# Layer norms in halves: statistics, root and reciprocal per half, one subtract-and-multiply per tile, and activation tables loaded one stage earlier

## The chip, the cores and the metric

The kernel runs on the 8 cores of one Trainium2 chip, each core with its own program data and no exchange between the cores. The metric is the device time of the slowest core, in microseconds (us). The median of three runs before the change is 1772.71 us.

## The reference

The reference is an audio tower of four layers over a tensor of four sequences of 750 positions and 64 channels. What matters here is how often a layer norm stands between two steps:

```
h = tok(x)
h = h + L0_attn(_layernorm(h))        # linear relu attention
h = h + L0_ffn(_layernorm(h))         # router, top 2 of 8 experts, gelu
h = h + L1_attn(_layernorm(h))        # tanh phases, sin, gates, its own norm inside
h = h + L1_ffn(_layernorm(h))         # heads, two norms over 16 channels
h = h + L2_attn(_layernorm(h))        # softmax attention
h = h + L2_ffn(_layernorm(h))         # product keys
h = h + L3_attn(_layernorm(h))        # 4 inner layers, two norms each, exp and gelu
h = h + L3_ffn(_layernorm(h))         # two RMS norms, router, silu
def _layernorm(x, axis=-1, eps=1e-05):
    m = mean(x); v = var(x)
    return (x - m) / sqrt(v + eps)
```

## The kernel before

Positions lie on partitions, in tiles of P = 124 positions by 64 channels. The first part of the program works on two sequences at a time (`nt` = 12 tiles), twice (b = 0 and 1); the second part on the core's own sequence (`nt` = NT = 6 tiles). The program is a long series of blocks. At the end of a block all engines meet, so a block lasts as long as its last engine, and the next one starts about a microsecond later. Order within an engine is the order in the code; between engines semaphores tell how far the other is.

`norm` (L467) is one such block. VectorE (DVE) takes the statistics of each tile (`bn_stats`, L498), forms mean and variance of each (`bn_aggr`, L501), adds eps to all variances (L503), subtracts the means in two halves (L507) while ScalarE (ACT) takes one square root over all tiles (L551), inverts (L510) and multiplies in two halves (L513). TensorE (PE) meanwhile issues matmuls of zeros (`keep`, L452 to L455; one is reckoned at 0.107 us), which keep its clock up, and then turns each tile as soon as `normed` counts it (L574; with `parts` a second matmul per tile, L576). The transposed tiles go from PSUM to SBUF in banks of four tiles: even banks by ACT (L557), odd banks by DVE (L540), or with `parts` all by ACT (L561) and then DVE (L544). Products (`jobs`, L642, taken out of PSUM at L654 and L657) follow in the same block. The number of zero matmuls is a constant of the code, 40 for 12 tiles and 23 for 6.

The form with statistics by tile is used 23 times: ten times with 12 tiles (two of them with `parts`, in `first_mixture`) and 13 times with 6 tiles, of which eight stand in the four inner layers (`inner_layer`) and two are not transposed (`inner_transformer`, `last_part`). Four more norms (over 16 channels, and the two RMS norms) use other code.

ACT holds one set of functions at a time. `tables` (L446) loads the set of a function if it is not the one loaded last in the program; the code takes sqrt, exp (which serves tanh too), sin, gelu and silu for different sets. Before, a load stands at the start of the block that needs it: sqrt at the head of a norm (L549), exp at the head of a softmax (`softmax_steps`, L1039; `softmax_block`, with `keep` of a set time), of an attention or of the inner layer's middle block (L2632), gelu or silu at the head of a mixture (`gated_mixture` L1798, `mixture` L1682). `route` (L1056) is a softmax over 8 experts, the choice of two, and three or one banks of turned gates; its PE part is `keep(3.9 + 0.26 nt)` ahead of the transposes (L1098).

Of the kernel before, what the change touches and what calls it, by code (L numbers as in the profile page):

```python
# [28 lines left out]
F32 = mybir.dt.float32  # L29
# [94 lines left out]
def constants():  # L124
# [20 lines left out]
        "half_pi": np.full((128, 1), np.pi / 2, np.float32),  # L145
        "experts": _rows(np.arange(8, dtype=np.float32)),
# [9 lines left out]
def layout(i):  # L156
# [81 lines left out]
    part_of = lambda k: ("late" if k in LATE else "first" if k in ("ident", "two_eyes", "later", "half_pi") else "phases" if k == "phases" else  # L238
# [116 lines left out]
class Tower:  # L355
# [111 lines left out]
    def norm(self, src, dst, groups, width, eps, center=True, gamma=None, beta=None, loads=None, turned=None, jobs=None, nt=None,  # L467
             parts=None, behind=None):
# [8 lines left out]
        scaled = gamma is not None or beta is not None  # L477
        banks = [(b, 4 * P * b, min(4, nt - 4 * b) * P) for b in range((nt + 3) // 4)]
        evens, odds = banks[0::2], banks[1::2]
        if by_tile:  # L480
            idle = 0.7 + 0.3 * nt + (0.1 * nt if gamma is not None else 0) + (0.1 * nt if beta is not None else 0)
        else:
            idle = 5.3 if center else 1.5 + 0.27 * nt
        flat = dst.rearrange("p g w -> p (g w)")
        with self.block() as block:
# [2568 lines left out]
```

## Time and profile before

| | |
|---|---|
| median of 3 runs | 1772.71 us |
| lowest and highest run | 1770.74 and 1780.06 us |
| span of the profiled execution, slowest core (core 4) | 1778.3 us |
| spans of the 8 cores | 1758.8 to 1778.3 us |
| table loads on ACT | 47 |
| zero matmuls (L455) | 2191 |

The profiled execution has no time of its own beside its span. A row of the timeline gives the start in us from the start of the span, the time from the start of the first to the end of the last instruction of a run of like ones, the engine, the line, the operation, output and input, their shapes and the count; in brackets stands the idle time before it and what ended it. Instructions of one engine overlap, so a run of twelve is shorter than twelve times one.

### The profile page before, as it was taken

The numbers are of one execution on the slowest core, as the hardware profiler recorded it, in microseconds if no ns is written. First come the engines' busy times: TensorE is split into PE (matmuls) and PEld (weight loads), VectorE is DVE, ScalarE is ACT, GpSimd is POOL, SyncE is SP. The second block draws the span as 40 slices with busy tenths as digits, with TensorE's granted clock in tenths as the row PEclk, the third lists the DMA queues.
The fourth block names the chain that finished last, engine by engine and source line by source line (L and its number), as shares of the span: only waits on it lengthen the run. The fifth ranks groups of instructions, "written<-read, shape, count | busy, mean of one in ns | idle before, by whom it ended". The sixth has DMA issues, their size and how long they took to land. (4 is left out here: it accounts for less than half of the span.)

```text
span 1778.3 us, 31448 instructions; the slowest of 8 cores (1758.8 to 1778.3 us)
## 1 busy us (share of the span) xinstructions
PE 1567.4 (88%) x8578; PEld 1108.1 (62%) x8578; DVE 1041.9 (59%) x3289; ACT 762.6 (43%) x1501; POOL 96.9 (5%) x301
## 2 busy tenths in 40 slices
PE   7889998899995889978399989999998999778887
PEld 4657667676674655476266656666665666656655
DVE  6557734455435644244778758866875665444534
ACT  3245542245521344413355546654654664333232
POOL 2100000100011000000300001100100000000200
PEclk9989999999988987789799989998999999998998
DMA  6300000000005000000021110112111000100000
GB/s 167 87 1 1 1 1 1 1 1 1 1 1 184 1 2 1 1 1 1 1 53 48 48 35 20 49 48 53 48 48 23 14 1 1 66 13 12 1 1 3
DMA packets 14719, 46.44 MB, mean 26 GB/s; under 512 B 2616, under 2 KB 7480, under 8 KB 13016
## 3 DMA queue, kind: packets, MB, share of 16 engines
q1 hardware_dynamic: 14552, 44.44, 8.3%
q8 instruction: 78, 1.28, 0.3%
q14 instruction: 89, 0.73, 0.1%
HBM read 38.14 MB, written 0.10 MB: 22 GB/s over the span
## 5 line engine op out<-in xcount | busy, mean ns | idle before, releaser
L2501 PE MATMUL psum<-hidden,tables 128*128 128x372 f32 x1024 | 409.3, 483 | 1.2 <-DVE hidden L2541 1.2
L455 PE MATMUL psum<-nothing_bf,ident_bf 124*124 124x248 bf16 x2191 | 290.7, 294 | 73.9 <-PEq L440 53.7
L455 PEld LDWEIGHTS psum<-nothing_bf,ident_bf 124*124 124x124 bf16 x2191 | 266.4, 150 | 92.3 <-issue 89.7
L2541 DVE SCALAR_TENSOR_TENSOR hidden<-psum,hidden 128x372 f32<-128x372 f32 x512 | 272.3, 542 | 87.6 <-ACT hidden L2511 83.2
L2511 ACT ACTIVATE hidden<-psum 128x372 f32<-128x372 f32 x512 | 245.2, 481 | 182.6 <-PE psum L2486 167.6
L2486 PE MATMUL psum<-score_parts,pair_of_keys 128*128 128x372 f32 x512 | 314.0, 618 | 2.7 <-PEq L440 2.7
L2501 PEld LDWEIGHTS psum<-hidden,tables 128*128 128x128 f32 x1024 | 185.9, 192 | 67.0 <-issue 8.0
L2486 PEld LDWEIGHTS psum<-score_parts,pair_of_keys 128*128 128x128 f32 x512 | 99.3, 194 | 64.6 <-issue 5.6
L449 ACT ACT_TABLE_LOAD x47 | 60.3, 1283 | 100.3 <-PEq L440 100.2
L1824 DVE TENSOR_TENSOR expert_hidden<-expert_hidden,psum 128x372 f32<-128x372 f32 x144 | 72.1, 541 | 35.4 <-ACT expert_hidden L1810 35.4
L1810 ACT ACTIVATE expert_hidden<-psum,weights_sequences 128x372 f32<-128x372 f32 x144 | 72.4, 570 | 44.6 <-PE psum L1754 44.6
L1328 DVE TENSOR_REDUCE block_maxima<-psum 124x4 f32<-124x496 f32 x96 | 54.0, 605 | 35.0 <-PE psum L1229 21.5
L815 DVE TENSOR_REDUCE neg_max_of_part<-psum 124x1 f32<-124x744 f32 (+4 forms) x66 | 42.8, 649 | 52.4 <-PE psum L739 45.9
L1754 PE MATMUL psum<-token_parts,mixture_weight_parts 128*128 128x372 f32 x288 | 70.1, 345 | 2.1 <-PEq L440 2.0
L890 ACT ACTIVATE probs<-psum,neg_max_of_part 124x744 f32<-124x744 f32 (+4 forms) x66 | 43.1, 654 | 47.0 <-DVE neg_max_of_part L816 40.7
L1754 PEld LDWEIGHTS psum<-token_parts,mixture_weight_parts 128*128 128x128 f32 x288 | 48.5, 188 | 21.6 <-issue 21.6
L1772 PE MATMUL psum<-expert_hidden,weights_sequences 128*64 128x372 f32 x288 | 53.8, 490 | 0.5 <-DVE expert_hidden L1824 0.5
L1226 PE MATMUL psum<-head_keys,head_queries 128*124 128x496 f32 (+3 forms) x128 | 46.7, 421 | 7.1 <-DMA head_queries<-zero_rows 4.6
L882 ACT ACTIVATE probs_t_of_part<-psum 124x496 f32<-124x496 f32 (+1 forms) x66 | 32.6, 494 | 44.8 <-PE psum L750 44.8
L1240 PE MATMUL psum<-head_queries,head_keys 128*124 128x496 f32 x84 | 45.9, 569 | 3.6 <-DMA head_queries<-maxima_turned 1.4
L991 POOL TENSOR_TENSOR probs_t_of_part<-probs_t_of_part,weights_shared 124x124 f32<-124x124 f32 x48 | 23.4, 493 | 391.5 <-ACT probs_t_of_part L917 375.3
L2199 POOL TENSOR_TENSOR pair_candidates<-best_of_side 124x32 f32<-124x32 f32 (+4 forms) x120 | 21.8, 216 | 415.6 <-DVE best_of_side L2164 415.6
(552 smaller groups left out, 2431.5 us busy)
## 6 DMA issues: line engine op xcount, KB each, us to landing
tables<-in_tables SPq DMA_DIRECT2D x8, 2048.0 KB, 8.2
windows<-in_x SPq DMA_DIRECT2D x12, 504.0 KB
score_parts<-score_parts SPq DMA_DIRECT2D x64, 93.0 KB, 2.2
layer_weights<-in_layers SPq DMA_DIRECT2D x5, 480.0 KB, 4.3
tables<-in_pack_late SPq DMA_DIRECT2D x1, 1872.0 KB, 7.9
weights_own<-in_pack_own SPq DMA_DIRECT2D x1, 1692.0 KB, 10.4
expert_hidden<-in_mixture SPq DMA_DIRECT2D x1, 1152.0 KB, 13.7
key_head_weights<-in_head_weights SPq DMA_DIRECT2D x4, 288.0 KB, 7.0
```

The costliest lines, as they stand in the source:

```text
L449: act.preload_act_table(func)
L455: pe.matmul(self.bank(bank)[0:P, 0:2 * P], self.identb[:, :], self.still[:, :], start=True, stop=True)
L1226: last = pe.matmul(B[0:P, c:c + m * P], QS(n, a)[:, tile(t)], KS(n)[:, P * k:P * (k + m)], start=True, stop=not diagonal)
L1328: dve.tensor_reduce(BM(n)[:, a, 4 * h:4 * h + size[h]], B[0:P, 0:size[h] * P].rearrange("p (b c) -> p b c", c=P), AX.X, ALU.max).then_inc( ...
L1754: last = pe.matmul(U(n), wt, src[:, cols(h)], start=(k == 0), stop=(k == 1))
L1772: pe.matmul(O(h)[D * c:D * c + D], out_w(e, c), G(n), start=(e == 0 and c == 1), stop=(e == experts - 1), skip_group_check=True).then_inc( ...
L1810: act.activation(G(n), U(n), ACT.Gelu, bias=hidden_bias(e, c)).then_inc(s["hidden_act"], 1)
L1824: dve.tensor_tensor(G(n), G(n), B(n // 2), ALU.mult).then_inc(s["hidden_used"], 1)
L2486: pe.matmul(Z(n), self.PICK[:, 128 * (c % 8):128 * (c % 8) + 128], self.SPLIT[:, u, c // 8, 0:width(u)], start=True, stop=True).then_inc(s ...
L2501: pe.matmul(KV(u), self.TABLES[u // 2][:, 128 * c:128 * c + 128], PK(m), start=(c == 0), stop=(c == NC - 1)).then_inc(s["pv_ready"], 1)
L2511: act.activation(E(n), Z(n), ACT.Exp).then_inc(s["exp_ready"], 1)
L2541: dve.scalar_tensor_tensor(PK(n), Z(n), 0.0, E(n), ALU.is_gt, ALU.mult).then_inc(s["picked"], 1)
```

## The change

`norm` with statistics by tile works in two halves of the tiles. DVE takes the statistics of the first half (with 12 tiles of two more, `second` = 8), aggregates the first half, takes the rest, aggregates it. Eps comes in as the bias of ACT's square root, which reads the variances where `bn_aggr` left them and is issued once per half. Per half DVE inverts and then issues one `tensor_scalar` per tile, (x - mean) * (1 / std), with both scalars read from SBUF; each counts one tile in `normed`. The zero matmuls of these norms become 23 (12 tiles), 14 (6 tiles) and 7 (6 tiles, not turned). A norm and a `route` are told which table the next stages need and load it behind their own square root or exp; the sine blocks load exp behind the sines.

```diff
-            idle = 0.7 + 0.3 * nt + ...
+            idle = 2.5 if nt > NT else 1.6
...
-                    for t in range(nt):
-                        last = dve.bn_stats(self.BN[:, t, :], src[:, t, :])
-                    link(last)
-                    for t in range(nt):
-                        last = dve.bn_aggr(self.MEANVAR[:, t, :], self.BN[:, t, :])
-                    link(last)
-                    dve.tensor_scalar(stat.unsqueeze(2), self.MEANVAR[:, :, 1:2], eps, None, ALU.add).then_inc(s["var_ready"], 1)
-
-                    halves = [(0, (nt + 1) // 2), ((nt + 1) // 2, nt)]
-                    for a, e in halves:
-                        dve.tensor_tensor(dst[:, a:e], src[:, a:e], self.MEANVAR[:, a:e, 0:1].broadcast_to((P, e - a, width)), ALU.subtract)\
-                           .then_inc(s["centred"], 1)
-                    dve.wait_ge(s["std_ready"], 1)
-                    link(dve.reciprocal(stat, stat))
-                    for i, (a, e) in enumerate(halves):
+                    def statistics(a, e):
+                        for t in range(a, e):
+                            last = dve.bn_stats(self.BN[:, t, :], src[:, t, :])
+                        last.then_inc(s["sum_ready"], 1)
+
+                    def mean_and_variance(a, e):
+                        for t in range(a, e):
+                            last = dve.bn_aggr(self.MEANVAR[:, t, :], self.BN[:, t, :])
+                        last.then_inc(s["var_ready"], 1)
+
+                    def invert(a, e):
+                        dve.reciprocal(stat[:, a:e], stat[:, a:e]).then_inc(s["centred"], 1)
+
+                    def scale(a, e):
+                        for t in range(a, e):
+                            dve.tensor_scalar(dst[:, t, :], src[:, t, :], self.MEANVAR[:, t, 0:1], stat[:, t:t + 1], ALU.subtract, ALU.mult)\
+                               .then_inc(s["normed"], 1)
+
+                    second = half + (nt - half) // 3 if nt > NT else nt
+                    statistics(0, half)
+                    statistics(half, second)
+                    dve.wait_ge(s["sum_ready"], 1)
+                    mean_and_variance(0, half)
+                    if second < nt:
+                        statistics(second, nt)
+                    dve.wait_ge(s["sum_ready"], 3 if second < nt else 2)
+                    mean_and_variance(half, nt)
+                    for i, (a, e) in enumerate(((0, half), (half, nt))):
+                        dve.wait_ge(s["std_ready"], i + 1)
+                        invert(a, e)
                         dve.wait_ge(s["centred"], i + 1)
-                        last = dve.tensor_tensor(dst[:, a:e], dst[:, a:e], stat[:, a:e].unsqueeze(2).broadcast_to((P, e - a, width)), ALU.mult)
-                        last.then_inc(s["sum_even"] if scaled else s["normed"], e - a)
-                    if scaled:
-                        dve.wait_ge(s["sum_even"], nt)
+                        scale(a, e)
...
                 self.tables(act, ACT.Sqrt)
-                act.wait_ge(s["var_ready"], 1)
-                act.activation(stat, stat, ACT.Sqrt).then_inc(s["std_ready"], 1)
-                if any(ACT.Tanh in job for job in jobs or ()):
-                    self.tables(act, ACT.Exp)
+                if by_tile:
+                    for i, (a, e) in enumerate(((0, half), (half, nt))):
+                        act.wait_ge(s["var_ready"], i + 1)
+                        act.activation(stat[:, a:e].unsqueeze(2), self.MEANVAR[:, a:e, 1:2], ACT.Sqrt, bias=self.w("eps")[0:P]).then_inc(s["std_ready"], 1)
+                else:
+                    act.wait_ge(s["var_ready"], 1)
+                    act.activation(stat, stat, ACT.Sqrt).then_inc(s["std_ready"], 1)
+                if table is not None:
+                    self.tables(act, table)
...
-    def route(self, probs, eps):
+    def route(self, probs, eps, table):
...
             @block.scalar
             def _(act):
+                self.tables(act, table)
                 for b, at, w in banks:
```

`table` is exp in the norms of `first_mixture` (b = 1; for b = 0 exp is loaded behind the phase sines of that block), `memory`, `head_inputs`, the second norm over 16 channels, `plain_attention`, `product_keys`, the first norm of an inner layer and both RMS norms; gelu in the second norm of an inner layer. `route` loads gelu, at the end of the kernel silu. The block of `memory` with the sines loads exp behind them. In the norm of `memory` the exp load stood in the norm before, too. The pack of weights loaded first gets one more column, `eps`.

## Rows read from the trace of the kernel before

**Rows 1.** The page's head.

```profile
span 1778.3 us, 31448 instructions; the slowest of 8 cores (1758.8 to 1778.3 us)
```

**Rows 2.** Spans and mean granted TensorE clock of two cores.

```profile
core 2: 1758.8 us, clock 0.947
...
core 4: 1778.3 us, clock 0.930
```

**Rows 3.** Groups by line: busy us, mean ns, then idle before and releasers.

```profile
L449 ACT ACT_TABLE_LOAD x47 | 60.3, 1283 | 100.3 <-PEq L440 100.2
...
L498 DVE BATCH_NORM_STATS2 tile_statistics_of_part<-first_h 124x6 f32<-124x64 f32 x48 | 6.5, 213 | 2.9 <-PEq L440 2.9
```

**Rows 4.** Timeline of the norm of 12 tiles in `memory`, b = 0.

```profile
213.76 1.62 DVE L498 BATCH_NORM_STATS2 tile_statistics_of_part<-first_h 124x6 f32<-124x64 f32 x12 [0.40 <-PEq L440]
...
215.48 0.91 DVE L501 BATCH_NORM_AGGREGATE mean_variance_of_part<-tile_statistics_of_part 124x2 f32<-124x6 f32 x12
216.49 0.17 DVE L503 TENSOR_SCALAR stat_of_part<-mean_variance_of_part 124x12 f32<-124x12 f32 x1
...
216.76 0.21 ACT L551 ACTIVATE stat_of_part<-stat_of_part 124x12 f32<-124x12 f32 x1 [1.75 <-DVE stat_of_part L503]
216.99 1.28 ACT L449 ACT_TABLE_LOAD   x1
217.51 0.22 DVE L510 RECIPROCAL stat_of_part<-stat_of_part 124x12 f32<-124x12 f32 x1
217.91 1.03 DVE L513 TENSOR_TENSOR xn_of_part<-xn_of_part,stat_of_part 124x384 f32<-124x384 f32 x2 [0.17 <-DVE stat_of_part L510]
...
218.61 1.67 PE L574 MATMUL psum<-weights_first,xn_of_part 124*64 124x124 f32 x12 [0.43 <-DVE xn_of_part L513]
...
219.89 0.67 DVE L540 COPY xt_of_part<-psum 64x496 f32<-64x496 f32 x1 [0.96 <-PE psum L574]
```

**Rows 5.** Windows view, L576 alone, in the norm of `first_mixture`, b = 1.

```profile
356.90:364.00 7.10, 5.11 (x24) 2.29 (x24) 1.00 0.01 3
```

**Rows 6.** Timeline of the first norm of the second inner layer.

```profile
1553.15 0.86 DVE L498 BATCH_NORM_STATS2 tile_statistics_of_part<-inner_stream 124x6 f32<-124x64 f32 x6 [0.40 <-PEq L440]
...
1556.21 0.89 PE L574 MATMUL psum<-weights_first,xn_of_part 124*64 124x124 f32 x6 [0.44 <-DVE xn_of_part L513]
...
1556.95 0.58 ACT L557 ACTIVATE xt_of_part<-psum 64x496 f32<-64x496 f32 x1 [1.75 <-PE psum L574]
```

**Rows 7.** Timeline of that layer's second norm and mixture.

```profile
1571.58 0.86 DVE L498 BATCH_NORM_STATS2 tile_statistics_of_part<-inner_stream 124x6 f32<-124x64 f32 x6 [0.32 <-PEq L440]
...
1576.39 0.58 ACT L557 ACTIVATE xt_of_part<-psum 64x496 f32<-64x496 f32 x1 [2.76 <-PE psum L574]
...
1577.34 1.49 PE L1640 MATMUL psum<-xt_of_part,folded_weights 128*128 128x372 f32 x4 [0.83 <-PEq L440]
1578.59 0.85 ACT L1688 ACTIVATE hidden<-psum 128x372 f32<-128x372 f32 x2
```

**Rows 8.** Windows view of zero matmuls: stretch, length, PE, PEld, granted clock, DMA.

```profile
1553.10:1556.10 3.00, 2.62 (x23) 2.41 (x23) 1.00 0.54 158
...
557.50:562.50 5.00, 4.57 (x23) 4.36 (x23) 0.60 0.97 273
...
1639.70:1644.00 4.30, 4.26 (x23) 4.08 (x23) 0.60 0.00 0
```

**Rows 9.** DVE timeline, `own_tiles`: tensor_scalar with a scalar read from SBUF.

```profile
1672.15 0.59 DVE L2687 TENSOR_SCALAR hidden_of_part<-xt_of_part,weights_shared 64x372 f32<-64x372 f32 x1 [0.32 <-PEq L440]
1672.66 0.40 DVE L2687 TENSOR_SCALAR own_inner_stream<-inner_stream,weights_shared 124x192 f32<-124x192 f32 x1
```

**Rows 10.** Timeline at the softmax over two gates, `memory`, b = 0.

```profile
281.21 0.18 DVE L1029 TENSOR_TENSOR gate_two<-gate_two,stat_of_part 124x24 f32<-124x24 f32 x1
282.19 0.22 ACT L1041 ACTIVATE gate_two<-gate_two 124x24 f32<-124x24 f32 x1
```

**Rows 11.** Zero matmuls ahead of the gates in `route`, b = 1.

```profile
367.73 10.03 PE L455 MATMUL psum<-nothing_bf,ident_bf 124*124 124x248 bf16 x65 [0.64 <-PEq L440]
```

More of the change, by code:

```diff
@@ L145, in constants @@
         "half_pi": np.full((128, 1), np.pi / 2, np.float32),
+        "eps": np.full((128, 1), 1e-5, np.float32),
         "experts": _rows(np.arange(8, dtype=np.float32)),
@@ L237, in layout @@
     first = lambda k, *names: k.startswith(names)
-    part_of = lambda k: ("late" if k in LATE else "first" if k in ("ident", "two_eyes", "later", "half_pi") else "phases" if k == "phases" else
+    part_of = lambda k: ("late" if k in LATE else "first" if k in ("ident", "two_eyes", "later", "half_pi", "eps") else "phases" if k == "phases" else
                          "begin" if first(k, "tok_", "a0_v", "a0_o") else
@@ L477, in norm @@
         scaled = gamma is not None or beta is not None
+        assert not by_tile or (eps == 1e-5 and not scaled)
+        half = (nt + 1) // 2
         banks = [(b, 4 * P * b, min(4, nt - 4 * b) * P) for b in range((nt + 3) // 4)]
@@ L1835, in first_mixture @@
         xs, gates = self.XS[:, :], self.GS[:, :]
-        self.norm(self.H, self.X, self.nt, D, 1e-5, parts=xs, jobs=[("t", self.wx("m0_r"), xs.bitcast(F32), self.RT, None)],
+        self.norm(self.H, self.X, self.nt, D, 1e-5, parts=xs, table=None if b == 0 else ACT.Exp, jobs=[("t", self.wx("m0_r"), xs.bitcast(F32), self.RT, None)],
                   behind=self.low_weights_and_sines if b == 0 else None)
-        self.route(self.RT, 0.0)
+        self.route(self.RT, 0.0, ACT.Gelu)
         w2 = self.w("m0_w2")
@@ L1903, in _ @@
             act.activation(r[0:D, :], r[0:D, :], ACT.Sin, bias=self.w("half_pi")[0:D, :], scale=-1.0).then_inc(s["phase_ready"], 1)
+            self.tables(act, ACT.Exp)
     def memory(self, b):
@@ L1945, in _ @@
                     act.activation(u[D:128], u[D:128], ACT.Sin, scale=PI_DOWN).then_inc(s["phase_ready"], 1)
+                self.tables(act, ACT.Exp)
             @block.vector
@@ L2005, in head_inputs @@
     def head_inputs(self):
-        self.norm(self.H, self.X, NT, D, 1e-5, turned=self.XT,
+        self.norm(self.H, self.X, NT, D, 1e-5, turned=self.XT, table=ACT.Exp,
                   jobs=[("t", self.wx("f1_hl"), self.XT[:, 0:L], self.SX, None)])
@@ L2101, in _ @@
                 last.then_inc(s["prod_ready"], 1)
-        self.norm(heads(self.A), heads(self.Y), NT * NH, HD, 1e-8, gamma=self.w("f1_fg"), beta=self.w("f1_fb"), turned=self.C1,
+        self.norm(heads(self.A), heads(self.Y), NT * NH, HD, 1e-8, gamma=self.w("f1_fg"), beta=self.w("f1_fb"), turned=self.C1, table=ACT.Exp,
                   jobs=[("t", self.wx("f1_fgate"), self.C1, self.GL2b, None)])
@@ L2131, in plain_attention @@
         xt = self.XT[:, 0:L]
-        self.norm(self.H, self.X, NT, D, 1e-5, turned=self.XT,
+        self.norm(self.H, self.X, NT, D, 1e-5, turned=self.XT, table=ACT.Exp,
                   jobs=[("c", self.wx("a2_q"), xt, self.QT, None), ("c", self.wx("a2_k"), xt, self.KT, None)])
@@ L2562, in product_keys @@
     def product_keys(self):
-        self.norm(self.H, self.X, NT, D, 1e-5, turned=self.XT)
+        self.norm(self.H, self.X, NT, D, 1e-5, turned=self.XT, table=ACT.Exp)
         self.first_cuts()
@@ L2670, in _ @@
                 last.then_inc(s["prod_ready"], 1)
-        self.norm(self.R, self.X, NT, D, 1e-5, turned=self.XT)
+        self.norm(self.R, self.X, NT, D, 1e-5, turned=self.XT, table=ACT.Gelu)
         self.mixture(self.R, self.XT, None, 128, lambda e, c: ([F[:, 192 + 128 * c:320 + 128 * c]],), None,
@@ L2773, in last_part @@
         xs = self.XS[:, :]
-        self.norm(R, X, NO, D, 1e-6, center=False, gamma=self.w("f3_2"), parts=xs,
+        self.norm(R, X, NO, D, 1e-6, center=False, gamma=self.w("f3_2"), parts=xs, table=ACT.Exp,
                   jobs=[("t", self.wx("f3_r"), xs.bitcast(F32), self.RT[:, 0:NO], None)], nt=NO)
         RT = self.RT[:, 0:NO]
-        self.route(RT, 1e-9)
+        self.route(RT, 1e-9, ACT.Silu)
         w2, ch, wide = self.wx("f3_w2"), F3_WIDE // 2, E3 * F3_WIDE
```

9 lines of the change are left out of this document (4 added, 5 removed).

## The prediction

> **What bounds the kernel now.** I began with the page's head [rows 1] and the cores [rows 2]. The slowest core needs 1778.3 us. Eight like cores differ by 19.5 us and their mean clocks go with it (0.947 at 1758.8 us, 0.930 at 1778.3). The chain of waits ends at the last addition and names no engine, since every block ends with a meeting of all. So a gain has to be read block by block: which wait ends last in it. I then read the groups by line for the prices [rows 3], and the timeline of a norm of each kind [rows 4 to 7].
>
> In a norm of 12 tiles [rows 4] one chain on DVE leads to the first transposition at 218.61, 4.85 us after the start at 213.76. Statistics take 1.62, aggregation 0.91, eps 0.17, with 0.1 between each; the square root starts 0.10 after eps has ended; the mean is subtracted beside it; the multiplication starts 0.40 after the reciprocal and the first transposition 0.70 after that. Then PE, at 0.14 per tile, sets the pace, and DVE's copy starts at +6.13. With 6 tiles [rows 6] the first transposition is at +3.06 and ACT's copy at +3.80. In another kind the same chain does not bind: in the second norm of an inner layer ACT's copy is at +4.81 [rows 7], because its 23 zero matmuls took 4.26 us or so in place of 2.62, at a granted clock of 0.60 [rows 8]. The row of head inputs and that of the last layer stand for five such norms. There the zero matmuls end last, not DVE.
>
> **Statistics in halves.** A bn_stats lasts 0.21 [rows 3] and twelve take 1.62, so one issues every 0.13; in the same way one bn_aggr every 0.07 [rows 4]. With 12 tiles, counted from the start: eight statistics until 1.02, six aggregates done at 1.5, first square root 1.6 to 1.8. Four statistics and six aggregates later DVE is free at 2.55; the second root is done at 2.95. The sqrt load, 1.28 us from the block's start [rows 3], is over before the first root. The reciprocal of the first half goes at 2.55, its first tile at 2.92.
>
> **One multiplication per tile.** No row shows a tensor_scalar of 64 columns with two scalars from memory. The nearest is own_tiles [rows 9]: one scalar, 372 columns, next start 0.51 later. The two lengths there differ by 0.19 for 180 columns, 1.06 ns each; 372 columns are 0.39, so 0.12 is left per instruction, and 64 columns are then 0.19. From below bn_stats over the same 64 columns gives 0.13. From above: if each had to end before the next, 0.27 (0.40 for 192 columns less 128 x 1.06 ns [rows 9]). I take 0.17, as the two near rows bracket it, and a length of 0.25. The second half has a reciprocal between (0.35). First transposition: 2.92 + 0.25 + 0.12 = 3.3, against 4.85. Last tile issued: 2.92 + 6 x 0.17 + 0.35 + 5 x 0.17 = 5.15; DVE copies at about 5.4, against 6.13. So 0.7 us is gained where the last tiles decide, 1.2 at 0.13, and 0.4 is lost at 0.27.
>
> - Eight norms of 12 tiles, turned only: 8 x 0.7 = 5.6 (bounds +9.6 and -3.2).
> - Two with parts: PE needs 7.1 us for its matmuls [rows 5], 0.59 per tile, and DVE is always ahead. Here the first tile decides: 2 x 1.5 = 3.0 (2.8 to 3.1).
> - Six norms of 6 tiles at full clock: statistics and aggregates end near 1.3, the first root at 1.5, first tile at 1.93, ACT's copy (it needs the fourth tile) at 3.5 against 3.80: 6 x 0.25 = 1.5 (bounds +2.5 and -0.6).
> - Five norms of 6 tiles at low clock: 14 zero matmuls at half clock, twice 2.62/23 = 0.11 each [rows 8], end at 3.1, in place of some 4.1. The turns then run at low clock and DVE's last tile comes at 3.4: I take 0.75 each, 3.7 (2.0 to 5.5).
> - Two not turned: the last multiplication ends at 3.3 as before: -0.2.
>
> The load behind the second root costs nothing. With 12 tiles it ends at 2.95 + 1.28 = 4.2, where the copy could start at 4.0, and the copies started only behind the turns of +4.85 before [rows 4]; with 6 tiles it ends at 3.0, ahead of the copy at 3.5. Behind the waiting ACT stand only its copies. The new `eps` column rides in a transfer that is there anyway. SP issues the same loads. In the norms that wait for layer weights the block gets 0.3 us shorter, and the landing is well inside it.
>
> A rule of the Trainium skill speaks against this edit. The page "VectorE: DVE Perf Modes", section "Rules for kernel authors", says that chained operations should be kept few, as each drains its pipe; the change puts twelve instructions in the place of four. The trace does not bear it out for small ones, as bn_stats starts every 0.13 us while one lasts 0.21 [rows 3, 4]. By the rule every multiplication would end before the next starts; the price of that is the upper bound above, and it is the second rival below.
>
> **The tables.** 47 loads stay 47. A load is worth only what it delays. At the softmax over two gates DVE is ready at 281.39, exp could start at 281.49 and starts at 282.19 [rows 10]: 0.7. The 56 zero matmuls of that block (6.0 us) then end about when DVE does, so I take 0.65, twice: 1.3. The two 12-tile routes have the same gap of 0.55, but on core 4 their 65 zero matmuls took 10.03 us [rows 11] where 65 x 0.107 is 7.0, and they end after the gates: nothing at low clock, 0.55 at full. I put 0.3 for both. Gelu in the inner mixtures starts at 1578.59, right behind its load; two of the four PE instructions that began at 1577.34 and take 1.49 suffice for it [rows 7], about 1578.2 with the way to ACT: 4 x 0.3 = 1.2 (0 to 2.4). The two gated mixtures, the softmax of the heads and silu: 1.0 together by the same reasoning (0 to 2). The exp loads of the attentions and of the inner layers are hidden: a maximum over the scores takes longer, so 0. Behind the sines ACT is idle for longer than a load.
>
> In the last route 43 zero matmuls at low clock end behind the gates too: 0. That makes 13 loads moved that are not wholly covered by a wait on DVE or PE.
>
> **The sum.** 5.6 + 3.0 + 1.5 + 3.7 - 0.2 = 13.6 for the norms, 1.3 + 0.3 + 1.2 + 1.0 = 3.8 for the tables, 17.4 together. Against the profiled execution 1778.3 - 17.4 = 1760.9. The median of the runs stands 5.6 below that execution, so 1755.3. PE has fewer zero matmuls, so I give 1.2 back for clock: 1756.5.
>
> **The rivals.**
> 1. The clock takes it back. The norms lose 17 or 9 zero matmuls; PE is busy for 2.5 of the first 3.3 us with 12 tiles, where it was busy for 40 x 0.107 = 4.3 of 4.85, and the clock could fall in the turns and products behind. A spell at low clock cost 1.0 us at ACT's copy (+4.81 against +3.80, [rows 6, 7]) and 1.64 us on 23 zero matmuls [rows 8]; say 1.3. To be slower by 0.5% (8.9 us) it must eat 17.4 + 8.9 = 26.3, so 20 more spells, one in nearly each of the 21 turned norms: 1782. For it speaks that five norms already fall low. Against it: the norm of rows 6 ran at full clock with PE idle for 0.44 ahead of the turns, the new gap is 0.7, and each norm gets shorter. Half as many spells, ten, give back 13: 1768, no change that can be told.
> 2. Small DVE instructions cost their full length, 0.27. Then the norms give -3.2 + 2.8 - 0.6 + 2.0 - 0.2 = 0.8, with the tables 4.6: 1768. For it speaks that no row has two scalars from memory; against it, the overlaps in [rows 9].
> 3. ACT is held for a second length of each uncovered load, while it empties ahead of it: 13 x 1.28 = 16.6 more gain, 1740. Against it speaks that the load of rows 4 starts 0.02 us behind the root. The Trainium skill has this rule (page "ScalarE: Activation LUTs", section "What ACT_TABLE_LOAD costs"): a drain of about 1380 ns beside the 1283 ns of the load. The trace agrees with the second figure and not with the first.
> 4. The edits do what they should, but zero matmuls of other blocks (route, softmax) at low clock hide all of the tables' part: 1760. It lies in the forecast's range.
>
> **How the numbers follow.** Forecast with rival 4: 0.69, own range 1748 to 1763 (multiplication at 0.13 gives 5 us more, at 0.19 some 2 less, phases of the clock about 4 either way). Rival 1 in full 0.05, by half 0.12; rival 2 0.11; rival 3 0.03. About 0.5% is what a measurement of this kernel can tell from no change. Faster by more than that (below 1763.8): 0.69 + 0.03 + 0.05 from the milder ends of rivals 1 and 2 = 0.77. Within: the rest of these two, 0.18. Slower: 0.05. Rivals 1 (by half) and 2 lie at 1768, so the range that leaves out no more than 2 in 10 reaches from 1745 to 1769.
>
> **What the profile after would show.** First transpositions of 12-tile norms at +3.3, of 6-tile norms at +2.3; tensor_scalar in norms 0.17 apart; DVE copies at +5.4; second norms of inner layers with ACT's copy near +4.0; exp 0.55 after the first maximum in softmax blocks; the first gelu 0.3 us earlier. Wrong would be: multiplications 0.25 apart, a mean clock below 0.93 on most cores, or products at low clock behind norms that ran at full clock before.

## The result: 1% slower, and what the profile after shows

The changed kernel takes 1792.95 us (median of 7 runs, 1784.25 to 1807.40) against 1779.61 us of the one before, run beside it (1770.24 to 1807.65). The ratio is 1.0096, 95% interval 1.0069 to 1.0124. The forecast was 1756.5 us with a range of 1745 to 1769: wrong in its sign. Executions with a disturbed die are left out of the ratios.

The page's head and three cores of the changed kernel (span, mean granted TensorE clock), to be read against [rows 1, 2]:

```profile
span 1782.7 us, 31030 instructions; the slowest of 8 cores (1768.3 to 1782.7 us)
...
core 2: 1779.6 us, clock 0.919
...
core 4: 1776.0 us, clock 0.923
...
core 7: 1782.7 us, clock 0.916
```

Single cores say little here: in the 100 executions of the kernel before that the ratios of this document rest on, core 2 alone took 1753.5 to 1786.5 us. All eight clocks now lie between 0.916 and 0.924; before all lay at 0.930 or above. Added up from the clock records of the trace and taken as a mean over the cores, PE had the lower of its two levels, 1.2 GHz, for 213 us before and for 282 us after. This sum, "half clock" from here on, is the number that the experiments follow, with the mean of the eight spans ("mean span"): 1765.7 us before, 1775.5 after. Averaged over those 100 executions the mean span before is 1767.3 us, and over the six of the changed kernel 1777.1.

Now the norm of [rows 4], in the timeline of the changed kernel (columns as there):

```profile
212.25 1.11 DVE L502 BATCH_NORM_STATS2 tile_statistics_of_part<-first_h 124x6 f32<-124x64 f32 x8 [0.40 <-PEq L441]
212.26 2.62 PE L456 MATMUL psum<-nothing_bf,ident_bf 124*124 124x248 bf16 x23 [1.06 <-PEq L441]
...
214.97 0.30 ACT L568 ACTIVATE stat_of_part<-mean_variance_of_part,weights_first 124x6 f32<-124x6 f32 x1 [0.80 <-DVE mean_variance_of_part L507]
215.06 1.43 DVE L515 TENSOR_SCALAR xn_of_part<-first_h,mean_variance_of_part,stat_of_part 124x64 f32<-124x64 f32 x6
215.29 1.28 ACT L450 ACT_TABLE_LOAD   x1
...
215.52 1.38 PE L594 MATMUL psum<-weights_first,xn_of_part 124*64 124x124 f32 x6 [0.65 <-DVE xn_of_part L515]
...
218.04 0.66 DVE L555 COPY xt_of_part<-psum 64x496 f32<-64x496 f32 x1
```

The first transposition stands at +3.27 us, as forecast (3.3). But six multiplications take 1.43 us: one starts every 0.22 us (less the last one's length of 0.31: 1.12 / 5). So the copy of DVE stands at +5.79, where 5.4 was forecast and +6.13 was before. And PE takes 1.38 us for six transpositions where it took 1.67 for twelve [rows 4]: it now waits between each two.

What this does to the products behind is seen in the norm of `relu_attention`, b = 1, on core 4. The windows view (stretch, its length, busy us of PE, PEld, DVE, ACT, POOL, granted clock, DMA share, GB/s) is given for three stretches, counted from the start of the statistics: 3.4 to 7.1 us (the rest of the norm), 7.1 to 11.9 us (products) and from there to the end of the block. Before:

```profile
317.98:321.68 3.70, 2.90 (x24) 2.23 (x21) 2.22 (x5) 1.01 (x2) 0.00 (x0) 1.00 0.00 0
321.68:326.48 4.80, 4.80 (x32) 3.94 (x32) 1.35 (x3) 1.74 (x5) 0.00 (x0) 1.00 0.00 0
326.48:330.84 4.36, 2.88 (x10) 1.42 (x8) 3.79 (x7) 2.73 (x6) 0.00 (x0) 1.00 0.00 0
```

After:

```profile
320.04:323.74 3.70, 3.14 (x17) 1.78 (x17) 2.89 (x12) 1.15 (x2) 0.00 (x0) 1.00 0.02 4
323.74:328.54 4.80, 4.80 (x24) 4.23 (x24) 0.56 (x1) 0.49 (x1) 0.00 (x0) 0.58 0.00 2
328.54:335.84 7.30, 5.82 (x14) 2.96 (x13) 4.59 (x8) 3.84 (x8) 0.00 (x0) 0.81 0.00 0
```

In the second stretch, 4.80 us, PE is never idle in either kernel, but it gets through 32 matmuls before and 24 after, at a granted 0.58. The same 24 products of 64 columns took 2.78 us before and 3.96 after, the 16 of 372 columns 5.22 and 7.42. The transpositions themselves still ran at 1.00: the norm is shorter (DVE's copy at +5.78 in place of +6.17), and its bill comes one stage later. The block lasts 19.3 us in place of 16.4.

In their own rows the tables did what was forecast. The softmax over two gates in the changed kernel, against [rows 10]:

```profile
282.21 0.18 DVE L1048 TENSOR_REDUCE stat_of_part<-gate_two 124x12 f32<-124x24 f32 x1 [1.11 <-PEq L441]
...
282.77 0.22 ACT L1061 ACTIVATE gate_two<-gate_two 124x24 f32<-124x24 f32 x1 [4.37 <-DVE gate_two L1049]
```

Exp starts 0.56 us after the first maximum, and the block lost 0.70 us. The same in the first inner layer, a second norm and its mixture, against [rows 7]:

```profile
1530.44 0.86 DVE L502 BATCH_NORM_STATS2 tile_statistics_of_part<-inner_stream 124x6 f32<-124x64 f32 x6 [0.32 <-PEq L441]
...
1534.16 0.58 ACT L577 ACTIVATE xt_of_part<-psum 64x496 f32<-64x496 f32 x1 [0.67 <-PE psum L594]
...
1535.34 3.07 PE L1661 MATMUL psum<-xt_of_part,folded_weights 128*128 128x372 f32 x8 [0.84 <-PEq L441]
1536.31 1.10 ACT L1709 ACTIVATE hidden<-psum 128x372 f32<-128x372 f32 x2 [1.57 <-PE psum L1661]
```

ACT's copy is at +3.72. Forecast was 4.0; before it stood at +4.59 in this layer and at +4.81 in the second layer, the one of [rows 7]. The first gelu starts 0.97 after the first product where it was 1.25 before in every layer. In the second and third layer of the changed kernel, on core 4, the mixture ran at half clock, and the same distance is 1.7.

One moved load is not free. In the norm with parts of b = 0 exp is loaded behind the sines, and on six of the eight cores of the changed kernel this load is the last instruction of the block, 0.1 to 0.9 us behind every other engine (0.3 us in the mean over the cores).

Since each block ends with a meeting of all engines, the two traces can be laid beside each other block by block. The table has the changes in us, means over the eight cores of one execution of each kernel, for 92 blocks; its last column is an experiment told below, the changed kernel with PE's rests between transpositions filled.

| blocks | forecast | after | rests filled |
|---|---|---|---|
| 8 norms of 12 tiles, turned | -5.6 | +7.2 | -2.7 |
| 2 with parts | -3.0 | -2.3 | -2.2 |
| 6 norms of 6 tiles forecast at full clock | -1.5 | +0.5 | -0.3 |
| 5 at low clock | -3.7 | -3.8 | -3.2 |
| 2 not turned | +0.2 | +1.0 | +1.0 |
| 2 softmaxes over two gates | -1.3 | -1.4 | -1.4 |
| 2 routes | -0.3 | 0.0 | +0.3 |
| 4 inner mixtures | -1.2 | +3.4 | +0.2 |
| 2 gated mixtures and the last one | -1.0 | -1.1 | -1.1 |
| 58 others | 0 | +6.3 | -1.1 |
| sum | -17.4 | +9.8 | -10.5 |

The losses stand where half clock has moved to: products behind norms, and blocks in which no edit was made. Of the 69 us that half clock has grown by, 27 lie in the eight turned norms of 12 tiles with their products (0.8 us before), 11 in the four inner mixtures (none before) and 29 in the 58 others; the five norms forecast at low clock lost 8. Of these eight norms on eight cores, 47 of 64 have more than 0.2 us of half clock in their block; before it was 6, with the rests filled it is 2.

### The profile page after: what moved, and what is told of

Its sections match the earlier page's. It is cut to its first block and busy times, and to the rows that moved or that the text cites. A ratio compares the mean times of both kernels' runs of the same rounds, so it can differ in the third digit from the quotient of the medians.

```text
span 1782.7 us, 31030 instructions; the slowest of 8 cores (1768.3 to 1782.7 us)
## 1 busy us (share of the span) xinstructions
PE 1569.4 (88%) x8293; PEld 1087.6 (61%) x8293; DVE 1051.7 (59%) x3395; ACT 770.9 (43%) x1524; POOL 96.9 (5%) x301
## 3 DMA queue, kind: packets, MB, share of 16 engines
q8 instruction: 76, 1.25, 0.3%
## 5 line engine op out<-in xcount | busy, mean ns | idle before, releaser
L456 PE MATMUL psum<-nothing_bf,ident_bf 124*124 124x248 bf16 x1906 | 257.0, 295 | 74.9 <-PEq L441 54.5
L456 PEld LDWEIGHTS psum<-nothing_bf,ident_bf 124*124 124x124 bf16 x1906 | 232.2, 151 | 93.8 <-issue 91.3
L594 PE MATMUL psum<-weights_first,xn_of_part 124*64 124x124 f32 x171 | 41.3, 286 | 14.3 <-DVE xn_of_part L515 14.1
```

The lines of the kernel that those rows point to most:

```text
L456: pe.matmul(self.bank(bank)[0:P, 0:2 * P], self.identb[:, :], self.still[:, :], start=True, stop=True)
```

## The experiments

Each kernel is timed against the one before on the same chip. Half clock and mean span come from one profiled execution; the column behind has the mean span averaged over all executions that the ratio rests on (5 to 12 of each kernel, 100 of the kernel before). From one execution to the next a kernel's mean span scatters by 1 to 4 us (standard deviation; 2.3 for the kernel before), so smaller differences are read from the averaged column. "Rest" is the time in which PE starts nothing (the distance from one start to the next less the time of one matmul) between the start of the norm of [rows 4] and its last transposition, added up from the trace (median of the cores).

| kernel | ratio, 95% interval | half clock | mean span | averaged | rest |
|---|---|---|---|---|---|
| before | 1 | 213 | 1765.7 | 1767.3 | 0.70 |
| after | 1.0096 (1.0069 to 1.0124) | 282 | 1775.5 | 1777.1 | 2.26 |
| a_keep_as_before | 0.9940 (0.9915 to 0.9965) | 217 | 1759.6 | 1758.3 | 0.53 |
| b_short_keep | 1.0128 (1.0092 to 1.0164) | 312 | 1791.1 | 1790.8 | 2.63 |
| c_tables_alone | 1.0001 (0.9981 to 1.0021) | 220 | 1766.9 | 1766.4 | |
| d_keep_between | 0.9933 (0.9911 to 0.9955) | 215 | 1760.0 | 1758.0 | 0.47 |
| f_gap_closed | 1.0027 (1.0009 to 1.0046) | 260 | 1768.9 | 1770.9 | 1.63 |
| g_between_alone | 0.9915 (0.9891 to 0.9940) | 212 | 1755.2 | 1754.9 | 1.11 |
| e_norms_alone | 1.0087 (1.0057 to 1.0118) | 285 | 1779.9 | 1780.4 | |
| h_norms_alone_keep | 0.9977 (0.9953 to 1.0001) | 225 | 1763.2 | 1762.2 | |
| i_wide_halves | 0.9896 (0.9857 to 0.9936) | 205 | 1751.9 | 1751.6 | 0.31 |
| j_between_and_plain | 0.9954 (0.9928 to 0.9979) | 233 | 1761.1 | 1760.7 | |
| k_tiles_alone | 1.0015 (0.9983 to 1.0047) | 214 | 1771.4 | 1772.3 | 1.03 |
| l_one_scalar (leaves out the means; one execution) | | 219 | 1742.3 | | 1.63 |
| m_keep_12 | 1.0017 (0.9992 to 1.0043) | 244 | 1763.7 | 1766.9 | |
| n_keep_6 | 1.0007 (0.9979 to 1.0034) | 256 | 1770.4 | 1767.5 | |
| r_wide_rest | 0.9966 (0.9948 to 0.9984) | 250 | 1762.3 | 1760.9 | 1.84 |
| p_other_start | 0.9934 (0.9910 to 0.9959) | 215 | 1756.5 | 1755.9 | |

**Zero matmuls put back, into the changed kernel.**

```diff
-            idle = 2.5 if nt > NT else 1.6
+            idle = 0.7 + 0.3 * nt
```

> The changed kernel, with 40 and 23 zero matmuls (15 in the two norms without transpositions) ahead of the transpositions in its norms, as the kernel before had, in place of 23, 14 and 7. Theory (clock): the 1% was lost because PE is less busy in the norms, so that more of the work behind runs at half clock: mean over the cores 282 us at half clock in the changed kernel, 213 in the one before. With the zero matmuls back it falls to 235 us or less, and the time to 0.994 to 0.999 of before, as the multiplication at 0.22 us a tile still brings DVE's copy 0.25 us forward and the tables' part stays. Rival (the new form of the norm or the moved tables cost by themselves): half clock stays near 280 us and the ratio at 1.008 or above, or worse, as the first transposition of a norm of 12 tiles goes back from +3.35 to +4.35.

0.9940 at 217 us: the clock theory holds, its rival falls. One line turns 1% slower into 0.6% faster, although it sets the first transposition back by a microsecond. With the transpositions then catching up with DVE, DVE's copy is still at the same place (+5.79).

**The short count alone, in the kernel before.** The line the other way round.

> The kernel before, its norms and tables as they were, with 23, 14 and 7 zero matmuls in the norms in place of 40, 23 and 15. Theory (clock): PE is idle from 2.5 to 4.85 us of each norm of 12 tiles, longer than in the changed kernel; half clock goes above 260 us and the ratio to before to 1.01 to 1.02. Rival (only the new form of the norm counts, its twelve multiplications at 0.22): no more half clock than 213 us, ratio 1.000, or 0.999 where the zero matmuls at half clock ended behind DVE.

1.0128 at 312 us, the theory again: the cut zero matmuls alone, with nothing else changed, cost at least as much as the whole change (the ratios' intervals overlap; in mean span it is 25.4 us against 9.8). These 25.4 us go with 99 us more at half clock.

**The tables alone.** The loads as in the changed kernel, `norm` otherwise as before.

> The kernel before with the activation tables loaded where the changed kernel loads them, the norms as before. Theory: worth what the two softmaxes over two gates show in the changed kernel (0.70 each) and 0.3 in each gelu of a mixture, 3 to 4 us in all: ratio 0.997 to 0.999, time at half clock as before within 15 us. Rival (a load now sits where it delays a copy or a product, or the shorter blocks move the clock): 1.003 or above.

Neither. The blocks with moved loads became 3.5 us shorter as forecast (1.4 in the softmaxes, 0.9 in the inner mixtures, 1.2 in the other three), but in that execution the mean span rose by 1.2 and half clock by 7: the norms with parts gave back 1.5 and blocks without an edit 3.7. Averaged over all executions the mean span is 0.9 us below before. A gain of 0.2% did not come through here; on top of the new norm it did, as the experiments on the norm alone show, below.

**Rests filled, ahead of the transpositions and between them,** and next each half of this edit by itself.

```diff
-            idle = 2.5 if nt > NT else 1.6
+            idle = 3.2 if nt > NT else 2.1
...
                         last.then_inc(s["turned"], 1)
+                        if parts is None and t + 1 < nt:
+                            self.keep(pe, 0.11)
```

> The changed kernel with zero matmuls up to the first transposition (29 with 12 tiles, 19 with 6, in place of 23 and 14) and one zero matmul between each two transpositions, which there stand 0.22 us apart. Theory (clock, and that PE's rest between spaced transpositions is part of it): half clock 240 us or less and ratio 0.993 to 0.998, the first transposition still at +3.4. Rival (zero matmuls between delay each transposition: at half clock each takes twice 0.107 and the turns, not DVE, set the pace): ratio 1.003 or above with turns 0.3 us apart or more.

As the theory says: 0.9933, 215 us, and the turns no further apart than DVE's 0.22.

> The changed kernel with its zero matmuls going on up to the first transposition (29 in place of 23 with 12 tiles, 19 in place of 14 with 6), nothing between the transpositions. Theory (the rest of PE ahead of the transpositions, 2.5 to 3.35 us, is what costs the clock): as the kernel with the old counts, half clock 205 to 235 us, ratio 0.993 to 0.997. Rival (the rests between transpositions 0.22 us apart, where they stood 0.14 apart, cost it): half clock 260 us or more, ratio 1.003 or above.

This is the first `idle` line alone. Both expectations missed, the rival's by less: 260 us and 1.0027. Closing the gap of 0.65 us ahead of the transpositions won back 22 of 69 us.

> The changed kernel with one zero matmul between each two transpositions and the 23 and 14 ahead of them as it has, so that PE still rests from 2.5 to 3.35 us. Theory (the rest ahead of the transpositions counts): half clock 255 us or more, ratio 1.003 to 1.010. Rival (the rests between transpositions count): half clock 235 us or less, ratio 0.997 or below. Both parts together: between the two.

This is the second part alone, and my theory of the gap falls: with the gap open but one zero matmul of 0.107 us in each rest of 0.11, half clock is 212 us and the ratio 0.9915, the lowest of the kernels built by zero matmuls only, though its interval overlaps that of d_keep_between. Nothing else differs: the first transposition stands at +3.27 and DVE's copy at +5.79 in this kernel, in d and f and in the changed one. The same stretches of core 4 as above, in this kernel:

```profile
312.24:315.94 3.70, 3.25 (x28) 2.35 (x27) 2.90 (x12) 1.15 (x2) 0.00 (x0) 1.00 0.00 0
315.94:320.74 4.80, 4.80 (x30) 3.82 (x30) 1.74 (x3) 1.93 (x4) 0.00 (x0) 1.00 0.02 5
```

DVE does the same in the same time (x12, 2.90 us in 3.70); PE has eleven matmuls more, and the products behind keep 1.00.

**The norm alone,** with the short counts and with the old ones; tables as before.

> The kernel before with the changed norm, its 23, 14 and 7 zero matmuls too, and the activation tables loaded where they were. Theory: the whole loss lies in the norm, and the tables' part gave 2 to 4 us back: ratio 1.010 to 1.014, half clock near 280 us. Rival (the moved tables have a share in the loss together with the norm, as the blocks behind become shorter): ratio 1.007 or below.

> The kernel before with the changed norm and tables where they were, but 40, 23 and 15 zero matmuls in the norms as before. Theory: the new form alone is worth 0.25 to 0.4 us in each norm of 12 tiles and 0.5 or so in a second norm of an inner layer, and costs 0.3 and 0.65 in the two norms that are not transposed: 4 us or so, ratio 0.997 to 0.999, half clock near 215 us. Rival (what the kernel with the old counts gained over the one before is the tables' part): 1.000 or above.

The first, 1.0087 at 285 us, lies between its two theories: the whole loss is the norm's, and by the ratios what the tables give on top cannot be told from nothing. The second came out as expected, 0.9977. The moved tables are all that stands between these two kernels and two others, and in mean span they show: 4.4 us from e_norms_alone to the changed kernel (averaged 3.3), 3.6 us from h_norms_alone_keep to a_keep_as_before (averaged 3.9), where 3.8 were forecast. In the kernel before they gave 0.9, averaged. So the norm (averaged -5.1 us) and the tables (-0.9) by themselves don't add up to both together (-9.0). Why is open; I suspect the phase of the clock, by which I mean at which points of the program the clock happens to fall.

**Wide operations in halves.** Per half one subtraction and one multiplication over all its tiles:

```diff
+                    def centre(a, e):
+                        dve.tensor_tensor(dst[:, a:e], src[:, a:e], self.MEANVAR[:, a:e, 0:1].broadcast_to((P, e - a, width)), ALU.subtract)\
+                           .then_inc(s["centred"], 1)
...
                     def scale(a, e):
-                        for t in range(a, e):
-                            dve.tensor_scalar(dst[:, t, :], src[:, t, :], self.MEANVAR[:, t, 0:1], stat[:, t:t + 1], ALU.subtract, ALU.mult)\
-                               .then_inc(s["normed"], 1)
+                        dve.tensor_tensor(dst[:, a:e], dst[:, a:e], stat[:, a:e].unsqueeze(2).broadcast_to((P, e - a, width)), ALU.mult)\
+                           .then_inc(s["normed"], e - a)
...
+            idle = 3.6 if nt > NT else 2.4
+                        if t + 1 == half and parts is None:
+                            self.keep(pe, 0.55 if nt > NT else 0.3)
```

> The changed kernel, statistics, root and reciprocal in two halves as it has them, but in each half one subtraction and one multiplication over all its tiles, as before, in place of a multiplication per tile (0.09 us per tile and operation where the multiplication per tile takes 0.22 for both); zero matmuls up to the first transposition (33 and 22) and 5 or 2 between the halves. Theory (the halves are right, the spaced transpositions and the 0.22 are what hurt): first transposition of 12 tiles at +3.75, the turns of a half 0.11 to 0.14 apart, DVE's copy at +5.0 to +5.3 against +5.86 and +6.13 before; half clock 225 us or less, ratio 0.989 to 0.994. Rival (PE's rest between the halves costs the clock as much): half clock 260 or more, ratio 1.000 or above.

0.9896 at 205 us, the lowest ratio of this study (its interval overlaps that of g_between_alone; averaged, its mean span is 3.3 us lower). Its norm, `memory`, b = 0:

```profile
209.74 1.11 DVE L502 BATCH_NORM_STATS2 tile_statistics_of_part<-first_h 124x6 f32<-124x64 f32 x8 [0.40 <-PEq L441]
209.74 3.68 PE L456 MATMUL psum<-nothing_bf,ident_bf 124*124 124x248 bf16 x33 [1.06 <-PEq L441]
...
211.67 0.55 DVE L511 TENSOR_TENSOR xn_of_part<-first_h,mean_variance_of_part 124x384 f32<-124x384 f32 x1
...
213.52 0.89 PE L599 MATMUL psum<-weights_first,xn_of_part 124*64 124x124 f32 x6
214.01 0.56 DVE L515 TENSOR_TENSOR xn_of_part<-xn_of_part,stat_of_part 124x384 f32<-124x384 f32 x1
...
215.25 0.67 DVE L560 COPY xt_of_part<-psum 64x496 f32<-64x496 f32 x1 [0.69 <-PE psum L599]
```

The first transposition is later than in the changed kernel (+3.78 against +3.27), DVE's copy earlier (+5.51 against +5.79; 5.0 to 5.3 were expected). Two wide operations are 1.1 us for six tiles, six small ones 1.43, and the first subtraction starts right behind the first root (211.36 to 211.66), ahead of the reciprocal at 212.55, so that only the multiplication stands behind it. Six transpositions take 0.89 us in one run.

**The same with PE at rest:** the wide form with 23, 14 and 7 zero matmuls and none between the halves.

> The kernel with halves and wide operations, but with the 23, 14 and 7 zero matmuls of the changed kernel and none between the halves: PE rests from 2.5 to 3.85 us and again for 0.5 us between the halves, and its transpositions stand 0.12 apart. Theory (any rest of PE in the norm counts, wherever it lies): half clock 260 us or more, ratio 1.000 to 1.010. Rival (only transpositions spread out one by one cost the clock): half clock 225 us or less, ratio 0.994 or below.

250 us of half clock against 205: that only transpositions spread out one by one cost the clock is refuted, a rest of 1.84 us in two large pieces does it too, if somewhat less than the 2.26 us of the changed kernel (282). Both numbers, 250 us and the ratio 0.9966, lie between my theory and its rival: the form gains more than I gave it, so 10.4 us of mean span lost still leave it ahead of before.

**Multiplications by tile alone,** in the kernel before with its 40 zero matmuls (root and reciprocal over all tiles):

> The kernel before with its tables, its statistics, root and reciprocal over all tiles and its 40, 23 and 15 zero matmuls, but one multiplication per tile in place of two subtractions and two multiplications. Theory (spaced transpositions): the zero matmuls go on until the first transposition at +4.3, so PE catches up with DVE behind it and then follows at 0.22 us; half clock 215 to 250 us, and DVE's copy at +6.5 against +6.13: 10 norms of 12 tiles lose 0.3 us each, ratio 1.002 to 1.008. Rival (twelve small instructions are no worse than four wide ones): copy at +6.1 or earlier and ratio 1.000 or below.

Half clock stays (214), the copy goes back to +6.33, and the ratio of 1.0015 cannot be told from 1, between theory and rival again. The averaged mean span is 5.0 us above before. The form costs DVE something, and with PE busy up to +4.3 it costs the clock nothing.

**Scalars from memory.** Less is computed here, as the expectation says.

```diff
-... self.MEANVAR[:, t, 0:1], stat[:, t:t + 1], ALU.subtract, ALU.mult)
+... 0.0, stat[:, t:t + 1] if nt > NT else 1.0, ALU.subtract, ALU.mult)
```

> The changed kernel with less computed: the mean isn't subtracted in any norm of this form; with 12 tiles the multiplication has the constant 0 and one scalar from memory, with 6 tiles two constants. Theory (a scalar from memory holds the next instruction up): 0.22 us between multiplications falls to about 0.17 with one and 0.13 with none. Rival (the pitch is that of any tensor_scalar of 64 columns): 0.22 stays in both. Half clock is expected to go down with a shorter pitch, as the transpositions follow it.

The groups by line and form (busy us, mean ns of one), one scalar and none:

```profile
L515 DVE TENSOR_SCALAR xn_of_part<-first_h,stat_of_part 124x64 f32<-124x64 f32 x48 | 8.6, 251 | 0.9
...
L515 DVE TENSOR_SCALAR xn_of_part<-inner_stream 124x64 f32<-124x64 f32 x48 | 6.4, 191 | 1.7
```

and both, in the changed kernel:

```profile
L515 DVE TENSOR_SCALAR xn_of_part<-first_h,mean_variance_of_part,stat_of_part 124x64 f32<-124x64 f32 x48 | 11.4, 312 | 0.9
```

191, 251 and 312 ns: each scalar read from memory adds 60 ns to one instruction. The starts stand 0.10, 0.165 and 0.22 us apart. So 0.17 us, the value I took, is the price with one scalar.

**Which norms, and which phase.** The old counts in the norms of 12 tiles only, in those of 6 only, and, as a test of the phase, g_between_alone with `t.keep(pe, 1.7)` turned into `t.keep(pe, 0.85)` in the very first block.

> The changed kernel with 40 zero matmuls in its ten norms of 12 tiles as before, and 14 or 7 in those of 6 tiles as it has. Theory: most of the loss sits in the norms of 12 tiles, with the longer rests and the long products behind: half clock 230 to 245 us, ratio 0.997 to 1.001. Rival (the norms of 6 tiles carry as much or more): half clock 250 us or more, ratio 1.003 or above.

> The changed kernel with 23 and 15 zero matmuls in its 13 norms of 6 tiles as before, and 23 in those of 12 tiles as it has. Theory: the mirror of the one before: half clock 260 us or so, ratio 1.003 to 1.008. Rival (the norms of 6 tiles carry it): half clock 240 us or less, ratio 1.000 or below.

> The kernel with one zero matmul between transpositions, with 7 in place of 15 zero matmuls in the very first block and nothing else changed. Theory (all that lies behind meets the clock at another phase, and this alone moves the time by some tenths of a per cent): ratio within 0.4% of 0.9915, 0.988 to 0.9955, with single blocks changed by 1 to 3 us in both directions. Rival (the phase evens out): 0.9905 to 0.9925, and no block behind the first changed by more than 0.3 us in the mean over the cores.

Both kinds carry the loss: 282 falls to 244 with the one, to 256 with the other, to 217 with both (38, 26 and 65). My guess that the norms of 12 tiles carry most of it was too strong; the ratios, 1.0017 and 1.0007, and the averaged mean spans, 1766.9 and 1767.5, cannot be told apart. The third has 0.9934 where 0.9915 had been, with the block of `head_attention` 1.1 us shorter and the first of `rank_sides` behind it 1.4 us longer. The two ratios' intervals overlap, and with one profile of each kernel I can't tell whether the change at the start moved these blocks, 500 to 800 us later, or whether they differ from one execution to the next anyway. So the phase is not shown by this run. The last miss is beyond the scatter:

> The changed kernel with one zero matmul between each two transpositions, and the two norms that are not transposed in the form they had before. Theory: these two norms took 3.97 and 4.15 us where they took 3.63 and 3.50, so 1.0 us less than with the zero matmuls between alone: ratio 0.990 to 0.992, half clock near 212 us. Rival (the phase of the clock behind the two norms changes and takes it back): 0.992 or above.

The two norms did get 0.8 us shorter together (3.51 and 3.82 us where g_between_alone has 3.97 and 4.15), but half clock was 233 us and the ratio 0.9954, and averaged the mean span is 5.8 us above g_between_alone. In the profiled execution the last softmax attention alone was 5.8 us longer. That the phase behind the two norms did it fits the rival; no run isolates it.

## Why the prediction was wrong

**The clock, rival 1: the step that failed.** "PE has fewer zero matmuls, so I give 1.2 back for clock." The clock took 16 to 20 us: the changed kernel and the same with old counts differ by 15.9 us of mean span for 65 us of half clock, and with rests filled by 20.3 for 70 (averaged over all executions 18.8 and 22.2). Over six pairs of kernels that differ only in zero matmuls (these two, d and f, i and r, e and h, b and before) a microsecond at half clock goes with 0.20 to 0.29 us of span; pairs that lie nearer to each other (m with a; m, n or f with the changed kernel) give 0.15 to 0.31. Between the forecast of -17.4 and the measured +9.8 lie 27.2 us, and filling the rests takes 20.3 of them back; 6.9 belong to the other steps below. I had the mechanism, its price per spell (1.3 us) and even its mark in the profile, "a mean clock below 0.93 on most cores", which came on all eight. I gave it 0.05 in full and 0.12 by half.

**What argued it away.** I counted the rest ahead of the transpositions ("the new gap is 0.7", measured 0.65) and compared it with a norm that bore 0.44. I left out that transpositions which follow multiplications leave PE a rest after each: by my own 0.17 us a tile it would have been 12 x 0.06 = 0.7 us more, and at 0.22 it is 1.3. The comparison of busy times that I wrote down, 2.5 of 3.3 us against 4.3 of 4.85, ended where the trouble began. Experiments f and g show the left-out part to be the larger one: closing the gap ahead won back 22 us of half clock, filling the rests between 70. The second argument, "each norm gets shorter", is no comfort: shorter norms fill no rests.

**Where I looked for it.** I named the products behind as a place where the clock could fall, but took the price of a spell from rows inside a norm, and asked whether a norm itself would run low. The rows show the cost in the products behind (24 matmuls for 32 in 4.80 us) and in blocks without an edit, +6.3 us.

**The multiplication.** Taken 0.17, measured 0.22, inside my bounds (0.13 to 0.27). At 0.22 the same sum gives 2.92 + 6 x 0.22 + 0.35 + 5 x 0.22 = 5.69 for the last tile and a copy just behind, measured +5.79; so 0.34 us a norm in place of 0.7, and 2.7 in place of 5.6 for eight. With 6 tiles it leaves ACT's copy at +3.72 where 3.5 was forecast and +3.80 was before, so most of the 1.5 us of the six norms went the same way. The nearest row [rows 9] has one scalar from memory, and I named that difference without pricing it, though one scalar more was the one unknown of that instruction. The Trainium skill, page "VectorE: DVE Perf Modes", has in its section "The DRAIN you can't avoid" that the next operation does not start until the pipe is empty, and, in the same place, that one which is not held starts earlier. The trace shows the second: starts 0.22 us apart at a length of 0.31. The advice that I weighed, from the section "Rules for kernel authors" of that page, to keep the number of operations small, would have led to the wide form. With the same zero matmuls the wide form (r_wide_rest, 0.9966) beat the small ones (1.0096), and here a start every 0.22 us with two scalars, against 1.1 us for two wide operations over six tiles, is what the rows show of the reason.

**The two norms not turned** were to lose 0.2 together and lost 1.0. In one of them, core 4:

```profile
1651.50 0.18 DVE L511 RECIPROCAL stat_of_part<-stat_of_part 124x3 f32<-124x3 f32 x1 [0.38 <-ACT stat_of_part L568]
1651.96 0.76 DVE L515 TENSOR_SCALAR inner_stream<-h,mean_variance_of_part,stat_of_part 124x64 f32<-124x64 f32 x3 [0.28 <-DVE stat_of_part L511]
1652.63 0.17 DVE L511 RECIPROCAL stat_of_part<-stat_of_part 124x3 f32<-124x3 f32 x1
1652.91 0.76 DVE L515 TENSOR_SCALAR inner_stream<-h,mean_variance_of_part,stat_of_part 124x64 f32<-124x64 f32 x3
```

From the first reciprocal to the end it is 2.17 us, where the one over all tiles and two wide multiplications took 0.99. A norm whose last tile alone counts gains nothing from halves.

**What held.** The first transpositions (+3.27 against 3.3; +2.40 against 2.3 with 6 tiles); the five norms at low clock, 3.7 and 3.8, though partly by luck, since half clock had moved out of them (17.9 to 9.5 us) into the inner mixtures (0 to 11.3), which lost 3.4 us; exp at 0.56 after the first maximum, gelu 0.3 earlier. Rival 2, full lengths, is refuted by starts 0.22 apart at 0.31. Rival 3, a second length per load, falls too: the softmax blocks lost 0.70 us, not 1.98. Rival 4 held in the routes only. The norms with parts came out below my bounds, 2.3 for 2.8 to 3.1; in one of them the exp load behind the sines, which I had put at nothing ("Behind the sines ACT is idle for longer than a load"), ends the block on six cores.

The tables' part is there in the blocks that have it, 3.5 us. It came through in mean span on top of the new norm (3.3 to 4.4 us) and hardly when made alone (0.9).

## What to carry to other kernels

Zero matmuls that keep PE's clock up are to be counted against all of PE's rests up to the last transposition, those between paced transpositions too, and their price is read in the stage behind. If an engine paces PE one small piece at a time, fill each rest; wide pieces, by which PE runs in bursts, are the faster form here, but they too need the rests around them filled (205 us of half clock against 250). Price a small DVE instruction by a row with as many scalars from memory as it has.

## What was not expected of the hardware

- A zero matmul of 0.107 us in each of the rests of about 0.11 between transpositions, in the norms without parts, brought half clock from 282 to 212 us and the time from 1.0096 to 0.9915 of before.
- Half clock does not follow the rest in a norm alone: with a rest of 1.63 us f_gap_closed has 260 us and l_one_scalar 219, though norms of l_one_scalar are shorter as well. What decides between them is open.
- Each scalar from memory adds 60 ns to a tensor_scalar of 64 columns (191, 251, 312 ns).
- In the middle block of the first inner layer DVE leaves the meeting at the block's start 0.28 us behind the other engines, on all cores, in the changed kernel and in every other one whose norms, the two not turned among them, multiply by tile in halves (a, d, e, f, g, h, l, m, n, p). It is not there in b, c, i, j, k and r; j differs from g in the two norms not turned only. Nothing in the trace holds it; the cause is open.
